# First inverse transform: its results are stored from SP's queue instead of ACT's

**Profile.** The page is one execution under the profiler, slowest core; times in us unless marked ns, Lnnn a source line. Parts: engine busy times, 40 slices in busy tenths (PEclk is TensorE's granted clock), DMA queues, the critical chain, the costliest instruction groups (busy, mean ns, idle before and its releaser), DMA issues. The chain is left out here.

```text
span 16261.9 us, 298044 instructions
## 1 busy us (share of the span) xinstructions
PE 11005.2 (68%) x109058; PEld 8114.0 (50%) x109058; DVE 9523.5 (59%) x20093; ACT 7395.5 (45%) x13170; POOL 4376.3 (27%) x3172
## 2 busy tenths in 40 slices
PE   8696667999999997999999899867715940000002
PEld 3493224777777776888888788532212410000001
DVE  3113445777777775666666433244465668888883
ACT  5211224777777774555554322433313544444440
POOL 0002344565655651111111255200005730000001
PEclk9757888999999998999999999988857975555555
DMA  6676673111111110111111499978896620000007
GB/s 258 174 145 203 215 243 115 41 43 39 42 42 42 42 42 31 61 44 42 52 53 42 145 363 364 325 238 358 364 376 206 183 76 9 10 10 9 10 10 290
DMA packets 1289991, 2177.92 MB, mean 134 GB/s; under 512 B 98836, under 2 KB 941988, under 8 KB 1221668
## 3 DMA queue, kind: packets, MB, share of 16 engines
q1 hardware_dynamic: 853124, 1613.43, 29.9%
q10 hardware_dynamic: 415008, 488.75, 9.2%
q0 software_dynamic: 20608, 58.22, 1.3%
HBM read 1370.06 MB, written 790.14 MB: 133 GB/s over the span
## 5 line engine op out<-in xcount | busy, mean ns | idle before, releaser
L731 POOL TENSOR_TENSOR la_s<-la_s,la_mx 128x512 f32<-128x512 f32 x2048 | 2094.3, 1044 | 1457.0 <-DVE la_mx L690 1456.7
L1928 PE MATMUL fp_tp<-fp_idn,fp_f 128*128 128x128 f32 x512 | 89.4, 344 | 2967.4 <-DMA fp_f<-ft 2950.0
L1928 PEld LDWEIGHTS fp_tp<-fp_idn,fp_f 128*128 128x128 f32 x512 | 77.8, 180 | 2979.6 <-issue 2761.2
L770 ACT ACTIVATE la_et<-la_pt 128x512 f32<-128x512 f32 x2048 | 1118.8, 600 | 737.6 <-PE la_pt L602 737.6
L602 PE MATMUL la_pt<-la_idn,la_s 128*128 128x128 f32 x8192 | 1152.0, 285 | 219.7 <-POOL la_s L731 219.2
L690 DVE TENSOR_REDUCE la_mx<-la_s 128x16 f32<-128x1024 f32 x1024 | 1243.6, 1215 | 17.7
L682 DVE TENSOR_TENSOR la_s<-la_ps,la_post 128x2048 f32<-128x2048 f32 x512 | 1168.4, 2282 | 31.5 <-PE la_ps L588 31.3
L602 PEld LDWEIGHTS la_pt<-la_idn,la_s 128*128 128x128 f32 x8192 | 904.2, 144 | 335.4 <-issue 235.3
L1801 ACT ACTIVATE cs_junk<-cs_num 8x256 f32<-8x256 f32 x1024 | 427.0, 417 | 1323.9 <-DVE cs_num L1862 1090.5
L895 PE MATMUL gm_xp<-gm_fws,gm_y 128*128 128x258 f32 x4096 | 962.8, 389 | 52.8 <-ACT gm_ri L968 52.8
L1232 PE MATMUL pj_pp<-pj_pw,pj_at 128*128 128x256 f32 x4096 | 926.4, 379 | 0.0
(11 more groups left out here) (272 smaller groups left out, 27499.7 us busy)
## 6 DMA issues: line engine op xcount, KB each, us to landing
f_xt<-in_x SPq DMA_DIRECT2D x128, 1024.0 KB, 8.0
i_xr<-in_x SPq DMA_DIRECT2D x64, 2048.0 KB
x<-pj_o SPq DMA_DIRECT2D x64, 2048.0 KB, 10.1
f_xt<-x SPq DMA_DIRECT2D x128, 1024.0 KB, 13.8
i_xr<-x SPq DMA_DIRECT2D x64, 2048.0 KB, 14.4
x<-i_xo ACTq DMA_DIRECT2D x64, 2048.0 KB, 14.5
mx_fw<-in_L_conv_fw SPq DMA_DIRECT2D x32, 2048.0 KB
x1l<-i_xo ACTq DMA_DIRECT2D x128, 512.0 KB, 10.7
```

The costliest lines, as they stand in the source:

```text
L731: nc.gpsimd.tensor_tensor(sv, sv, mb, ALU.subtract).then_inc(s_sub, 1)
L770: nc.scalar.activation(et[:, k % RT].rearrange("p h n -> p (h n)"), t_bank(S, i)[:, :, :].rearrange("p h n -> p (h n)"), ACT.Exp).then_inc ...
```

**Timings so far.**

| | us |
|---|---|
| median of 3 runs | 16272.47 (16264.12 to 16278.23) |
| the profiled execution, its own time | 16263.63 |
| its span, first to last instruction | 16261.9 |
| DVE in this stage (1339 to 2600), busy | 532.72 of 1261 |
| PE there, busy | 792.29 |

**Computes.**

```python
x_ft = jnp.fft.rfft2(xt, s=(M, N)) / scale_fwd
a = x_ft[:, :, :nm, :nm]
blk1 = _complex_matmul_2d(a, fw1)
blk2 = _complex_matmul_2d(a, fw2)
...
out = jnp.fft.irfft2(out_ft, s=(N, M))
...
res = out @ W + b
return jax.nn.relu(res + out)
```

**Change tried.** The four stores of a piece leave ACT's program and go into a function `store` of SP's program. SP asks for them behind the load of the input two pieces on, on the strength of the wait that this load has anyway; the stores of an image's last two pieces stand behind the first two loads of the next image, and those of the last image's last two at the end, each with a wait of its own. The initial increments and the final waits of `s_store` move to SP as well. SP's loop is split so that the first image stands alone. ACT keeps the evictions, the squares and the small store of the statistics.

```diff
+                def store(b, wc):
+                    j = wc % 2
+                    for s, out in enumerate((out_l, out_g)):
+                        for r in range(2):
+                            sp.dma_start(out[bass.ds(b, 1), r * P:(r + 1) * P, :, wc * NW:(wc + 1) * NW, :]
+                                         .rearrange("a p u n c -> (a p) u (n c)"),
+                                         xo[:, j, s * CH:(s + 1) * CH].rearrange("p (r u n c) -> p r u (n c)", r=2, u=WIN, c=HALF)[:, r])\
+                                .then_inc(s_store[j], 16)
+
-                def body(b, more):
+                def body(b, first, more):
                     for wc in range(NP):
                         if more and wc == 3:
...
                         sp.dma_start(xr[:, wc % 2, :, :],
                                      res[bass.ds(b, 1), :, wc * WC:(wc + 1) * WC, :]
                                      .rearrange("a (r p) w c -> p (a r) (w c)", p=P)).then_inc(s_x[wc % 2], 16)
+                        if wc >= 2:
+                            store(b, wc - 2)
+                        elif not first:
+                            store(b - 1, NP - 2 + wc)
...
+                for wc in (NP - 2, NP - 1):
+                    sp.wait_ge(s_fused, (B - 1) * NFQ + (wc + 1) * 2 * NB + HELD)
+                    store(B - 1, wc)
+                for j in range(2):
+                    sp.wait_ge(s_store[j], (B * (NP // 2) + 1) * 64)
...
                     for wc in range(NP):
-                        j = wc % 2
                         act.wait_ge(s_fused, b * NFQ + (wc + 1) * 2 * NB + HELD)
-                        for s, out in enumerate((out_l, out_g)):
-                            for r in range(2):
-                                act.dma_start(...)
                         act.wait_ge(s_sum, b * NP + wc + 1)
-                        nc.scalar.activation(sq[:, :], xo[:, j, :], ACT.Square).then_inc(s_sq, 1)
+                        nc.scalar.activation(sq[:, :], xo[:, wc % 2, :], ACT.Square).then_inc(s_sq, 1)
```

More of the change, by code:

```diff
@@ L2048, in body @@
                                      .rearrange("a (r p) w c -> p (a r) (w c)", p=P)).then_inc(s_x[wc % 2], 16)
+                        if wc >= 2:
+                            store(b, wc - 2)
+                        elif not first:
+                            store(b - 1, NP - 2 + wc)
                 modes(0)
-                if B > 1:
-                    with sp.Fori(0, B - 1) as b:
-                        body(b, True)
-                body(B - 1, False)
+                for j in range(2):
+                    sp.sem_inc(s_store[j], 64)
+                body(0, True, B > 1)
+                if B > 2:
+                    with sp.Fori(1, B - 1) as b:
+                        body(b, False, True)
+                if B > 1:
+                    body(B - 1, False, False)
+                for wc in (NP - 2, NP - 1):
+                    sp.wait_ge(s_fused, (B - 1) * NFQ + (wc + 1) * 2 * NB + HELD)
+                    store(B - 1, wc)
+                for j in range(2):
+                    sp.wait_ge(s_store[j], (B * (NP // 2) + 1) * 64)
             @block.tensor
@@ L2226, in _ @@
                 act.sem_inc(s_sst, 16)
-                for j in range(2):
-                    act.sem_inc(s_store[j], 64)
                 def finish(b):
@@ L2244, in body @@
                     for wc in range(NP):
-                        j = wc % 2
                         act.wait_ge(s_fused, b * NFQ + (wc + 1) * 2 * NB + HELD)
-                        for s, out in enumerate((out_l, out_g)):
-                            for r in range(2):
[L2249 to L2252, removed]
                         act.wait_ge(s_sum, b * NP + wc + 1)
-                        nc.scalar.activation(sq[:, :], xo[:, j, :], ACT.Square).then_inc(s_sq, 1)
+                        nc.scalar.activation(sq[:, :], xo[:, wc % 2, :], ACT.Square).then_inc(s_sq, 1)
                 for_images(act, body, finish)
-                for j in range(2):
-                    act.wait_ge(s_store[j], (B * (NP // 2) + 1) * 64)
                 act.wait_ge(s_sst, B * 16 + 16)
```

**Outcome.** New time over old: 0.9904, so faster.

| | before | after |
|---|---|---|
| median, us | 16274.34 | 16117.92 (16112.89 to 16122.25) |
| ratio, after to before | | 0.9904 (95%: 0.9892 to 0.9916) |
| profiled execution, its span | 16261.9 | 16112.4 |
| stage's last total of POOL's sums begins | 2598.99 | 2446.05 |

The stage ends 152.9 us earlier, and the medians differ by 156.4, so the gain lies in the stage that was edited.

The account below looks back on a forecast made before the run. Bound: ACT held in store issues, PE waiting for its squares, DVE for PE. Gains of 7 x 11.8 + 11.2 + 7 x 10.5 = 167.3 us gave 16096 profiled, 16105 as median; range 16040 to 16215.

Parts of the forecast that it names:

- The chain ACT, PE, DVE: In the edited stage, ACT waits 550.5 us in its own queue, PE 396.8 for its squares, DVE 361.1 for PE.
- image term: From SP's request for piece 2's x to piece 7's end: 98.9 us instead of 110.7, gain 11.8 in seven images.
- turnover term: At an image's end, PE's waits for squares go and its last sums shorten: 10.5 us, seven times.
- the 13.6: DVE's start of piece 2, in us after SP asks for its x: 2.1 + 11.5, where it was 42.7.
- 364 GB/s from the projection: Mean rate where one SP queue carries loads and stores together; taken for 4.19 MB a piece, giving 11.5 us.
- The 347 GB/s of stores alone: Separate check of the piece time: stores 6.0 us at this rate, with x at 5.3 us together 11.3.
- the first place: Early in an image: ACT held 32.42 us issuing piece 0's stores, so its square came late and DVE idled 36.02 us.
- What must hide: Within 11.5 us a piece: POOL's sum of 8.86 us, and PE's sums of 1.92 to 3.64 us beside a transform.
- The kept rhythm: Inside an image, transfers keep 13.1 us a piece and turnovers still gain: 16182 us; chance 0.20, shared with half the turnover.
- The blocked SP: SP held in a store's issue delays the next load, engines run dry, 18.0 us a piece: 16417 us; chance 0.08.
- The cheap zx: Within an image, stores fill what zx leaves unused, so zx costs 11.5 instead of 21 us: 16039 us; chance 0.05.

**Why the prediction was right, and where not.**

*Bound.* The chain ACT, PE, DVE was real: its waits went, and the time with them. But freeing ACT alone, with two queues, gave 20.9 us of 152.9 (92.3 once the bias was on POOL), and one queue alone 30.3. My sum added an image term and a turnover term as if each had one cause. Each needs both: the image wants one queue and punctual squares, the turnover wants a free ACT and a POOL that is done, which the even pieces provide. The sum came out near because the change does both at once.

*Inside an image: the mis-sized term.* I had 98.9 us, measured were 102.4, so the gain is 8.3 us an image (7.9 by the means) and not 11.8. Piece 2 starts 1.5 us later than the 13.6; piece 3 follows 31.5 after it (I had 32.5); the four further intervals are 12.2 instead of 11.5, 2.8 us in all. The failed step is the rate: 364 GB/s from the projection for this mix of loads and stores. Here the queue, never idle, gave

```profile
DMA packets 17731, 16.80 MB, mean 350 GB/s; under 512 B 320, under 2 KB 16704, under 8 KB 16704
```

in 1686 to 1734 after. At 350, 4.19 MB take 12.0 us. The 347 GB/s of stores alone was the nearer row. The last image's gain was 8.8 (80.35 instead of 89.1), not 11.2.

*The start of piece 2.* I was right that it moves to some 14 us, and wrong to see a gain in it: with zx on ACT it starts 20 us later, and the image is no longer. What I called the first place lost time, as far as the runs show, because loads and stores ran in two queues: every kernel here that has them so fuses its pieces in pairs, and none with one queue for both and a free ACT does (with one queue and ACT held the intervals go 10.7 and 15.6 us by turns in some images). How the turns by the packet lead to pairs was not traced.

*The turnover.* PE's sums of the last pieces are there without the waits of the earlier trace rows:

```profile
1740.35 1.92 PE L2094 MATMUL i_sums<-i_sq,i_share 128*32 128x512 f32 x16
1742.20 2.14 PE L2112 MATMUL i_fp<-i_km,i_zx 64*128 64x256 f32 x16
...
1746.06 1.92 PE L2094 MATMUL i_sums<-i_sq,i_share 128*32 128x512 f32 x16
```

The gain is 12.4 us (12.6 by the means), I had 10.5. I left out that the second sums also shrink, from 3.35 to 1.92: 5.24 + 1.72 + 3.58 + 1.43 = 12.0. What shrinks them is TensorE's clock, which the prediction did not look at. Over the two sums before and the first one after, the granted clock (the third figure from the end) was

```profile
1796.70:1800.40 3.70, 3.66 (x18) 0.69 (x18) 0.00 (x0) 0.00 (x0) 3.70 (x1) 0.50 1.01 379
1808.60:1812.00 3.40, 3.40 (x18) 0.71 (x18) 0.00 (x0) 0.84 (x1) 0.00 (x0) 0.55 0.00 0
```

```profile
1740.30:1742.30 2.00, 2.00 (x19) 0.52 (x18) 1.15 (x5) 0.00 (x0) 0.93 (x1) 1.00 0.84 253
```

A clock of 0.50 is the lower of its two levels, 1.2 and 2.4 GHz; it fell to that at the end of PE's 5.24 us of idling, and right behind the 3.58 us. Without the idling the same sums ran at the higher level. So a wait of PE cost its own time and, on top, 3.15 us of slower sums a turnover.

*The sum.* 7 x 8.3 + 8.8 + 7 x 12.4 = 153.7, against 152.9 in the stage; the prediction's 167.3 was 14 too high, the image term 27 too high, the turnover term 13 too low. That the forecast came within 13 us of the median is so in part luck: the two errors have opposite signs.

*What must hide.* POOL's sum did. In three images the profile names POOL for piece 2's wait, as here in the second:

```profile
1508.24 2.74 DVE L2221 SCALAR_TENSOR_TENSOR i_xo<-i_fp,i_xr 128x256 f32<-128x256 f32 x8 [9.17 <-POOL i_acc L2243]
```

But the program asks there for POOL's copy of piece 0 alone, which was done at 1496.1. The last store of piece 0 had landed at 1507.97, 0.27 us before the start, and 0.27 us is the distance for piece 2 in every image behind the first, also where no sum of POOL ends nearby. POOL's sum of piece 1, which ended at 1508.2, fell in between by chance.

*Rivals.* The kept rhythm would have shown 13.1 us a piece, and 12.2 even ones came. The blocked SP was there (23.13 us in one pair of stores) and cost nothing that the runs show, since the queue it filled was not empty. The cheap zx did not come: it costs 18.7 to 19.5 us.

*The rule of the Trainium skill that I weighed* ("Perfetto Trace Analysis", section DMA Optimizations) says only that it may make sense to give inputs to one issuing engine and outputs to another. It is measured the other way here: with a free ACT and the bias out of POOL's way, two queues still end the stage 60.7 us later than one.

**What to carry to other kernels.**

Where loads and stores of the same buffers share the DMA engines, one queue in the order in which the buffers come free can keep them busy where two queues left gaps here; look for stretches without traffic between bursts. Two causes in one chain do not add: undo each alone before giving each a share of the gain. A transfer that nothing hides, like zx, is best moved into a stretch where the engines are idle: one digit here gave 64 us more.

**What the runs showed of the hardware.**

- Two DVE additions of a row of 64 took 9.23 us instead of 0.45 beside POOL's sums, and 0.70 us when POOL did them itself.
- PE's sums of a piece's squares took 1.92 us at a granted clock of 1.00, and 3.64 at 0.50 after PE had idled for 5.24 us.
- Queues take turns nearly packet by packet whatever a packet holds: 118 packets with 3.34 MB against 108 with 0.84 MB. The Trainium skill, "DMA: Bandwidth & Descriptors", section Queues, rings and completion order, says that an engine goes round the queues that have work, a packet at a time. The counts agree; whether its packet, which holds several descriptors, is what the profile counts as one is not shown here.
- zx came at 199 GB/s in two transfers and at 237 in eight, where stores ran at 347; the cause stayed open.
- The scan stage, untouched by every edit, was 34 and 40 us shorter in the two kernels with the bias on POOL than in the same kernels without that edit (2646 and 2639 us from the first to the last start of the instruction below, 2675 to 2686 in the twelve other kernels). First and last start of one of DVE's instructions there, in the changed kernel and in the last one with the bias on POOL:

```profile
L1859 DVE TENSOR_SCALAR cs_sm<-cs_sm x1024: 200/201/202, 13087.7 to 15766.9; 8x1 f32<-8x1 f32 x171
```

```profile
L1859 DVE TENSOR_SCALAR cs_sm<-cs_sm x1024: 200/201/202, 13148.3 to 15794.0; 8x1 f32<-8x1 f32 x171
```

That is 2679.2 and 2645.7 us for 1024 equal steps of equal instruction times. DVE's idle time ahead of single instructions differs, but what makes it differ was not found, and nothing here tells.
